# Output scale folded into w_down, residual in the output instruction, clip on GpSimd, merged scales, mixing matmuls in 32x32 array parts, mixing blocks from a table

### What does this kernel compute?

```python
W = weights[condition]                      # 64 batches, each picks one of 16 (32x32) matrices
y = einsum('bct,bcd->bdt', x, W)            # x: 64 x 32 x 512 float32
h = y.reshape(-1, 512).astype(bfloat16)     # 2048 rows of 512
# dynamic_quant(v, inv): xs = v * inv; scale = max(absmax(xs, row) / 127, 1e-8)
#                        q = clip(round(xs / scale), -127, 127)
qg, sg = dynamic_quant(h, inv_gate); qu, su = dynamic_quant(h, inv_up)
gate = (qg @ w_gate.T) * sg * s_wgate       # 512 -> 256
up   = (qu @ w_up.T)   * su * s_wup
inter = clip(silu(gate) * up, -10, 10).astype(bfloat16)
qi, si = dynamic_quant(inter, inv_inter)
out = x + ((qi @ w_down.T) * si * s_wdown).reshape(x.shape)   # 256 -> 512
```

### What does the change do?

The output's weight scale is multiplied into w_down at the start; the scaled matrix is split into three bf16 parts, so the down product of a tile has 6 matmuls of 512 columns instead of 2. The output instruction multiplies by the row's scale and adds x (the separate residual on GpSimd goes). The clip moves from VectorE to GpSimd. The scales of tile i's input and of tile i-3's intermediate are worked out by one pair of instructions. Tiles 0 and 1 take their mixing blocks from a table in SBUF, copied by VectorE and ScalarE; tiles 2 and 3 stay block-diagonal; from tile 4 on two tiles at a time are mixed by 32x32 matmuls, on blocks from 16 transfers and a second copy of x in another layout. The order of work on the engines changes with it.

```diff
@@ sync
             sp.dma_start(token_row[:, :], token.unsqueeze(0)).then_inc(row_in, 16)
+            for j in range(PER // 2):
+                sp.dma_start(table[j * C:(j + 1) * C, :, :], mix_w.rearrange("s c d -> c s d")).then_inc(table_in[j], 16)
             load(0)
             load(1)
-            sp.wait_ge(row_in, 16)
-            sp.wait_ge(mix_zero, 1)
-            for t in range(2):
-                for j in range(PER // 2):
-                    early_block(t, j)
+            sp.dma_start(down[PARTS][:, :].rearrange("p (b k) -> p b k", k=I),
+                         w_down.rearrange("(b p) k -> p b k", p=P)).then_inc(w_in[2], 16)
             load(2)
-            for j in range(PER):
-                early_block(2, j)
+            sp.wait_ge(picked_in, 16)
+            sp.dma_start(picked_dram, picked[:, :]).then_inc(picked_out, 16)
...
             sp.wait_ge(picked_out, 16)
...
             for j in range(PER):
-                sp.dma_start(mix_all[j * C:(j + 1) * C, EARLY:TILES, j * C:(j + 1) * C],
...
+                sp.dma_start(mix_first[j * C:(j + 1) * C, PICKED:FIRST, j * C:(j + 1) * C],
+                             picked_dram.rearrange("(k j) (c d) -> j c k d", j=PER, c=C)[j, :, PICKED:FIRST, :]
+                             ).then_inc(first_in, 16)
+            for r in range(PER):
+                for g in range(TILES // PER):
+                    b = (g * PER + r) * PER
+                    sp.dma_start(mix_late[r * C:(r + 1) * C, g, :, :],
+                                 picked_dram[b:b + PER, :].rearrange("j (c d) -> c j d", c=C)).then_inc(late_in, 16)
             sp.dma_start(inv_mid[:, :], inv_inter.partition_broadcast(P)).then_inc(mid_in, 16)
-            sp.dma_start(s_out[:, :], s_down.partition_broadcast(P)).then_inc(s_out_in, 16)
-            for t in range(4, 11):
-                load(t)
+            for t in range(4, 10):
+                load_late(t)
             for t in range(TILES):
+                if exists(t + FIRST):
+                    load(t + FIRST)
+                if exists(t + 10):
+                    load_late(t + 10)
                 store(t)
@@ gpsimd
+            def clip(t):
+                pool.wait_ge(inter_done, t + 1)
+                nc.gpsimd.tensor_scalar(clipped[t % 2][:, :], inter[t % 2][:, :], LIMIT, -LIMIT,
+                                        ALU.min, ALU.max).then_inc(clip_done, 1)
-            def residual(t):
...
-            load_weight(0, w_gate)
             diagonal(0, ident_bf16)
-            load_weight(1, w_up)
             pool.wait_ge(token_in, 16)
             pool.indirect_dma_start(picked[:, :], None, mix_w.rearrange("s c d -> s (c d)"),
...
+            load_weight(0, w_gate)
+            load_weight(1, w_up)
             diagonal(1, ident_f16)
-            for i in range(TILES + 7):
+            for i in range(TILES + 5):
                 if exists(i - 4):
                     smooth_mid(i - 4)
-                if exists(i - 7) and i - 7 < TILES - 1:
-                    residual(i - 7)
                 if exists(i):
                     smooth(i)
+                if exists(i - 3):
+                    clip(i - 3)
@@ scalar
+            for j in range(PER // 2, PER):
+                act.dma_start(table[j * C:(j + 1) * C, :, :], mix_w.rearrange("s c d -> c s d")).then_inc(table_in[j], 16)
...
+            act.dma_start(s_dn[:, :], s_down.rearrange("(b p) -> p b", p=P), allow_slow_non_contiguous=True).then_inc(s_dn_in, 16)
...
-            for i in range(TILES + 6):
+            for i in range(TILES + 7):
+                if exists(i - 2):
+                    quantise(i - 2)
                 if exists(i - 6):
                     qm_out(i - 6)
-                if exists(i - 2):
-                    quantise(i - 2)
                 if exists(i - 5):
                     quantise_mid(i - 5)
-                if exists(i - 3):
-                    gate_silu(i - 3)
                 if exists(i):
                     y_out(i)
                 if exists(i - 2):
                     q_out(i - 2)
+                if exists(i - 3):
+                    gate_silu(i - 3)
@@ vector
+            def place(t, j):
+                s = dve.value_load(token_row[0:1, t * PER + j:t * PER + j + 1], min_val=0, max_val=S - 1)
+                nc.vector.tensor_copy(mix_first[j * C:(j + 1) * C, t, j * C:(j + 1) * C],
+                                      table[j * C:(j + 1) * C, bass.ds(s, 1), :].rearrange("c o d -> c (o d)")
+                                      ).then_inc(placed_dve, 1)
-            def scale_in(t):
...
+            def scales(i):
+                first, last = (0 if exists(i) else 2), (3 if exists(i - LAG) else 2)
...
+                nc.vector.tensor_scalar(scale[:, i, first:last], maxima(i)[:, first:last], 1.0 / QMAX, LEAST_SCALE,
                                         ALU.mult, ALU.max).then_inc(scale_done, 1)
+                dve.wait_ge(scale_done, i + 1)
+                nc.vector.reciprocal(rscale[:, i, first:last], scale[:, i, first:last]).then_inc(rscale_done, 1)
             def down_out(t):
...
-                nc.vector.scalar_tensor_tensor(ffn[t % 2][:, :], o_ps[:, :], scale_m[:, t:t + 1], s_out[:, :],
-                                               ALU.mult, ALU.mult).then_inc(ffn_done, 1)
+                nc.vector.scalar_tensor_tensor(res[t % RES][:, :], o_ps[:, :], scale[:, t + LAG, 2:3],
+                                               x_sb[:, t * T:(t + 1) * T], ALU.mult, ALU.add).then_inc(res_done, 1)
+            def down_with_scale():          # down[0] = w_down * s_dn, 128x1024 f32, waits for w_down and s_dn
...
+            def down_rest(j):               # down[j] = down[j - 1] - its bf16 top half, 128x1024 f32
...
+            def down_weight_out(j):         # d_t[j] <- transposed part j, 128x1024 bf16
...
+            for t in range(PICKED):
+                for j in range(PER // 2):
+                    place(t, j)
+            down_with_scale()
             smooth_gate(0)
+            down_rest(1)
             amax_in(0)
-            scale_in(0)
+            scales(0)
+            down_rest(2)
...
@@ tensor
+            def mix_of_row_group(y, r, blocks, xs_of_group):
+                for j in range(PER):
+                    last = nc.tensor.matmul(y[j * C:(j + 1) * C, :], blocks[r * C:(r + 1) * C, j, :],
+                                            xs_of_group[r * C:(r + 1) * C, j, :], start=True, stop=True,
+                                            tile_position=(r * C, j * C))
+            def mix_pair(t):
+                if t == FIRST:
+                    pe.wait_ge(late_in, 16 * TILES)
+                for u in (t, t + 1):
+                    pe.wait_ge(x_late_in[u], 16)
+                pe.wait_ge(ybf_done, t)
+                for u in (t, t + 1):
+                    mix_of_row_group(y_ps[u % 2], u % PER, mix_late[:, u // PER, :, :],
+                                     x_late[:, u // PER - 1, :, :]).then_inc(y_done, 1)
...
-            def down_products(p, parts):
-                for j in range(parts):
+            def down_products(p):
+                for j in range(PARTS):
                     for c in range(IC):
...
-            for i in range(3, TILES + 6):
+            gate_up(0)
+            transpose_q(1)
+            down_weight(1)
+            for i in range(4, TILES + 7):
+                if exists(i) and i % 2 == 0:
+                    mix_pair(i)
                 if exists(i - 3):
                     gate_up(i - 3)
-                if exists(i):
-                    mix_in_batch(i)
                 if exists(i - 2):
                     transpose_q(i - 2)
```

More of the change, by code:

```diff
@@ L24, in adaln_ffn @@
     TC, IC = T // P, I // P
-    EARLY = 3
-    WARM_UP = 52
+    PICKED = 2
+    FIRST = PER
+    LAG = 3
+    WARM_UP = 16
     RES = 4
-    AHEAD = 4
     x_rows = x.rearrange("b c t -> (b c) t")
@@ L55, in adaln_ffn @@
         s_in = sb("s_in", [P, 2, I], F32)
-        s_out = sb("s_out", [P, T], F32)
-        raw = [sb(f"raw{j}", [P, 3, 1024], F32) for j in range(PARTS)]
-        w_t = [sb(f"w_t{j}", [P, 3, 1024], BF16) for j in range(PARTS)]
+        s_dn = sb("s_dn", [P, TC], F32)
+        raw = [sb(f"raw{j}", [P, 2, 1024], F32) for j in range(PARTS)]
+        down = [sb(f"down{j}", [P, 1024], F32) for j in range(PARTS + 1)]
+        w_t = [sb(f"w_t{j}", [P, 2, 1024], BF16) for j in range(PARTS)]
+        d_t = [sb(f"d_t{j}", [P, 1024], BF16) for j in range(PARTS)]
         ones = sb("ones", [P, 1], F32)
         rest = sb("rest", [P, 1024], F32)
-        rest_sums = sb("rest_sums", [P, 2], F32)
+        rest_sum = sb("rest_sum", [P, 1], F32)
         flag = sb("flag", [1, 1], F32)
-        mix_again = sb("mix_again", [P, P], F32)
+        mix_again = sb("mix_again", [P, PER, C], F32)
+        x_again = sb("x_again", [P, PER, T], F32)
         x_sb = sb("x_sb", [P, TILES * T], F32)
[L66 to L70, removed]
+        x_late = sb("x_late", [P, TILES // PER - 1, PER, T], F32)
```

(136 more changed lines are left out.)

212 lines of the change are left out of this document (95 added, 117 removed).

### What does the profiler show before the change?

The page is one execution under the profiler, slowest core; times in us unless marked ns, Lnnn a source line. Parts: engine busy times, 40 slices in busy tenths (PEclk is TensorE's granted clock), DMA queues, the critical chain, the costliest instruction groups (busy, mean ns, idle before and its releaser), DMA issues.

```text
span 95.5 us, 1583 instructions
## 1 busy us (share of the span) xinstructions
PE 57.8 (61%) x425; PEld 37.1 (39%) x430; DVE 72.2 (76%) x174; ACT 62.9 (66%) x113; POOL 67.6 (71%) x57
## 2 busy tenths in 40 slices
PE   0697487474946869568495774959657654226500
PEld 0696134362633545435364343634435332112000
DVE  4300037819899899999999999999999999993440
ACT  5000016847798998989989898898988975503100
POOL 5505067723875959999999999999999486557600
PEclk9999956999999999999999999999999999955555
DMA  0779739969541230527244270230202203022241
GB/s 34 227 283 385 187 109 263 258 82 316 217 114 13 103 110 3 141 79 214 72 163 136 84 210 29 93 117 0 110 0 110 91 22 113 1 109 110 110 167 59
DMA packets 8796, 12.05 MB, mean 126 GB/s; under 512 B 3026, under 2 KB 3922, under 8 KB 8786
## 3 DMA queue, kind: packets, MB, share of 16 engines
q1 hardware_dynamic: 7906, 10.08, 34.0%
q0 software_dynamic: 400, 1.31, 3.9%
q10 hardware_dynamic: 480, 0.54, 2.1%
HBM read 7.47 MB, written 4.46 MB: 125 GB/s over the span
## 4 chain that ended last, share of the span: by engine, by line
DVE 55%; DMA 18%; issue 9%; PE 8%; ACT 4%; SPq 1%; ACTq 0%; DVEq 0%; POOLq 0%
DVE y_ps L359 13%; DVE ffn L406 12%; DVE gu L373 10%; DMA inv_in<-in_L_ffn_inv_up 7%; DVE gu_ps L378 7%; DMA raw<-in_L_ffn_w_down 6%; DMA picked<-in_L_cond_weights,tokens 5%; DVE amax_m L390 4%; PE gu_ps L582 4%; PE o_ps L610 3%; ACT q_t L269 3%; DVE rscale L367 2%; DVE rest L414 1%; DVE rest_sums L418 1%; DVE scale_m L395 1%
## 5 line engine op out<-in xcount | busy, mean ns | idle before, releaser
L206 POOL TENSOR_TENSOR xs<-y_bf,inv_in 128x1024 f32<-128x1024 bf16 x15 | 32.1, 2141 | 8.3 <-ACT y_bf L255 7.7
L582 PE MATMUL gu_ps<-w_t,q_t 128*128 128x256 bf16 x128 | 16.7, 274 | 17.8 <-ACT q_t L269 17.8
L262 ACT ACTIVATE q<-xs,rscale 128x512 f32<-128x512 f32 x32 | 21.4, 724 | 1.0 <-DVE rscale L367 0.9
L222 POOL TENSOR_TENSOR res<-ffn,x_sb 128x512 f32<-128x512 f32 x15 | 19.1, 1271 | 2.7 <-DVE ffn L406 2.7
L359 DVE TENSOR_REDUCE y_ps<-xs 128x2 f32<-128x1024 f32 x16 | 19.5, 1219 | 1.9 <-POOL xs L204 1.1
L582 PEld LDWEIGHTS gu_ps<-w_t,q_t 128*128 128x128 bf16 x128 | 11.3, 98 | 21.4 <-ACT q_t L269 20.4
L560 PE MATMUL y_ps<-x_sb,mix_all 128*128 128x512 f32 x32 | 17.5, 630 | 2.8 <-DMA mix_all<-in_L_cond_weights 2.2
L255 ACT ACTIVATE y_bf<-y_ps 128x512 bf16<-128x512 f32 x16 | 9.3, 580 | 11.6 <-PE y_ps L560 11.6
L269 ACT ACTIVATE q_t<-qt_ps 128x1024 bf16<-128x1024 f16 x16 | 16.2, 1013 | 0.3 <-PE qt_ps L566 0.3
L215 POOL TENSOR_TENSOR xm<-clipped,inv_mid 128x256 f32<-128x256 bf16 x16 | 11.7, 733 | 3.6 <-DVE clipped L385 3.6
L406 DVE SCALAR_TENSOR_TENSOR ffn<-o_ps,scale_m,s_out 128x512 f32<-128x512 f32 x16 | 11.9, 743 | 2.8 <-PE o_ps L610 2.8
(11 more groups left out here) (40 smaller groups left out, 56.5 us busy)
## 6 DMA issues: line engine op xcount, KB each, us to landing
x_sb<-in_x SPq DMA_DIRECT2D x16, 256.0 KB, 3.9
out<-res SPq DMA_DIRECT2D x16, 256.0 KB, 2.0
raw<-in_L_ffn_w_gate POOLq DMA_DIRECT2D x1, 512.0 KB
raw<-in_L_ffn_w_up POOLq DMA_DIRECT2D x1, 512.0 KB
raw<-in_L_ffn_w_down SPq DMA_DIRECT2D x1, 512.0 KB, 5.6
inv_in<-in_L_ffn_inv_gate ACTq DMA_DIRECT2D x1, 256.0 KB, 4.2
inv_in<-in_L_ffn_inv_up ACTq DMA_DIRECT2D x1, 256.0 KB, 6.8
picked_dram<-picked SPq DMA_DIRECT2D x1, 256.0 KB, 3.2
```

Source lines behind the costliest of these rows:

```text
L206: nc.gpsimd.tensor_tensor(xs[t % 2][:, :, :], y_bf[t % 2][:, :].unsqueeze(1).to_broadcast([P, 2, T]), inv_in[:, :, :], ALU.mult).then_inc( ...
L222: nc.gpsimd.tensor_tensor(res[t % RES][:, :], ffn[t % 2][:, :], x_sb[:, t * T:(t + 1) * T], ALU.add).then_inc(res_done, 1)
L262: nc.scalar.activation(q[t % 2][:, m, :], xs[t % 2][:, m, :], ACT.Copy, bias=ROUND_TO_F16, scale=rscale[:, t, m:m + 1]).then_inc(q_done, 1)
L582: last = nc.tensor.matmul(gu_ps[p][:, m, :], q_t[p][:, m, c, :], w_t[j][:, m, c * I:(c + 1) * I], start=(j == 0 and c == 0), stop=(j == pa ...
```

### How long did it take before?

| | us |
|---|---|
| time, median of 3 runs (lowest, highest) | 98.93 (98.22, 99.86) |
| the profiled execution's own time | 97.45 |
| its span in the trace | 95.5 |
| busy: PE / PEld | 57.8 / 37.1 |
| busy: DVE | 72.2 |
| busy: ACT | 62.9 |
| busy: POOL | 67.6 |

### What was predicted before the run?

The prediction took VectorE to bound the steady stretch before the change and ScalarE after it. Its terms, -2.8 steady, +3.5 start, +1.4 and -0.7 tail, summed to +1.4, so 100.3 us, likely between 96.3 and 104.5.

### Faster or slower?

The edit cost 9.5% of the run time.

| | before | after |
|---|---|---|
| time, median (lowest, highest), 10 executions each, us | 98.82 (96.5, 103.39) | 107.0 (105.82, 110.14) |
| ratio, 95% interval | | 1.095 (1.085 to 1.106) |
| profiled execution, us; its span | 97.45; 95.5 | 109.59; 108.0 |
| busy PE / DVE / ACT / POOL, us | 57.8 / 72.2 / 62.9 / 67.6 | 72.3 / 69.7 / 63.4 / 56.5 |

The kernel became 9.5% slower.

What follows compares the result with a forecast made beforehand.

Steps and rivals of the forecast that it cites:

- Steady stretch: Middle tiles: the bound passes from VectorE to ScalarE, 3.87 us a tile, 0.2 less than before; 2.8 us gained over 14 tiles.
- Start: Way into tile 4's mix: tile 1's gate product near 28.7 us instead of 23.98, 4.7 later; 3.5 lost after backlog.
- The sixteen issues: Block transfers for tile 4 on, issued by one sequencer: about 7.6 us, from four such issues taking 1.90.
- the landing: Tile 4's second copy of x, after its issue: some 2.5 us to land, tile 4 mixed at about 28.2.
- The wait for the gathered blocks: Round trip through memory at the start: begins at 11.5 us and lets the block issues start at 14.7.
- The other terms: Rest of the start's sum: 1.9 us for tiles 2 and 3, about 1.5 us for the issues after the late blocks.
- The regained backlog: After the stall at tile 4: work piled up there wins back perhaps 1.2 us of the 4.7 lost.
- Tail: Last tiles: 1.4 us lost to six-matmul down products, less 0.7 for the residual that ended the chain.
- The strongest way to the other side: At the start: gather's indices land earlier, sixteen issues end about 4 us sooner, steady gain stays whole, giving 96.3 us.

### Why the forecast named the cause and undersized it

The main cause of the 9.5% is the late arrival of what the mix of tiles 4 and 5 needs. Sixteen small block transfers are issued one after the other, and only then the second copies of x, six in a row; tile 1's gate product, which stands behind that mix on TensorE, started at 36.65 us instead of 23.98. With only twelve of the sixteen issues moved behind the copies, the kernel took 99.15 us (lowest 97.4) instead of 107.0 (105.82); with the new mixing undone it took 99.9 (98.15). The kernel before took 98.82 (96.5). What stands between 99.15 and a gain is a start that remains 5.1 us later than before (tile 1's gate product at 29.05 us instead of 23.98). It uses up the 4.9 us that this kernel gains from there to the scaling of tile 15 (81.47 - 29.05 = 52.4 us, before 57.3).

Point by point:

- **Steady stretch, right.** The forecast passed the bound from VectorE to ScalarE and put a tile at 3.87 us. It measured 3.76 (before 4.07), with ScalarE busy 9.87 of 10 us. With a third of the down product's matmuls the period stayed at 3.76, so TensorE was not the bound. Between tile 1's gate product and the scaling of tile 15 the change gave 3.7 us, where 2.8 and 1.2 from work piled up, together 4.0, were forecast.
- **Start, mechanism right, size wrong; here the forecast failed.** It added up the wait for the gathered blocks, the sixteen issues, the issue of the copies and 2.5 us for their landing, and put tile 1's gate product at 28.7 us; it started at 36.65. The sixteen issues themselves were sized well (7.6 forecast, 7.54 measured). The step that failed most is the landing: the second of the two copies that the mix needs took 7.8 us instead of 2.5, 5.3 more. The wait for the gathered blocks added 1.7: the issues began at 16.43 instead of 14.7, because the gather, issued at 4.32, took 8.9 us and not the 4.8 of before. And from the start of the mix to the gate product 1.89 us passed where 0.5 was forecast: the idle TensorE had fallen to half clock, so the mix took 1.96 us instead of 1.09. The other terms were 0.4 too high; in all the gate product came 8 us later than forecast. Why a copy took 7.8 us is only in part known: six were in flight at 234 GB/s, and one at a time lands in 3.3 to 4.0; but when only two were issued together, ahead of the blocks, they too took 6.3 and 7.2.
- **The regained backlog, wrong.** 1.2 us were to come back from work piled up in the stall. The 14 tiles after it flowed at 3.83 us each (53.67 / 14), slower than the period of 3.76, and at 3.74 (52.42 / 14) where the stall was small: nothing came back. Moving the mix behind the products that were ready on TensorE gained 1.4 us in the median (3.0 in the lowest time): ScalarE too takes tiles in order, and its cast of tile 4 stands ahead of its copy for tile 2.
- **Tail, open.** It was to lose 1.4 us by the longer down product and to gain 0.7 by the residual that goes. In the profiled execution it grew by 3.5 us, with the clock at half and 3.7 us between outputs (100.09 to 103.80). In an execution of the kernel with only the mix moved on TensorE, in which the clock held, it was 14.3 us, as long as before (14.2). The two remainder parts of w_down, their preparation included, cost 1.7 us in the lowest times (97.4 with three parts, 95.72 with one) and 2.9 in the medians.
- **The strongest way to the other side** was an earlier end of the sixteen issues. The gather's indices did land earlier (gather issued at 4.32 us instead of 8.02), but the gather then took as much longer, the data was written out at 13.22 instead of 12.82, and the issues ended later than forecast.

In the total, -2.8 + 3.5 + 1.4 - 0.7, the steady stretch and the start had the right sign, but the 3.5 for the start should have been 12.7, and that alone took the time out of the range of 96.3 to 104.5.

What the remaining 5.1 us at the start are is shown in part. With the new mixing undone, and so without second copies of x, 4.3 of them remain (28.24 us). There the sequence of waits leads from the gather (4.32 to 13.42 us) over memory to the blocks of tile 2, which were fetched directly before; tile 2's mix starts at 21.00 us instead of 15.67, and the transposes of tile 0 stand behind it on TensorE. What earlier blocks alone would give back was not tested. The second and third pass of w_down on VectorE are not the limit (28.99 us without them, 29.05 with them). They may become it: the first quantising of tile 0, which waits for VectorE, starts at 18.90 us in the kernel with the mixing undone, at 17.45 without these two passes, and started at 15.76 before.

### What carries over to other kernels?

A list of transfers on one sequencer is a queue: put first what the next tile needs and give it a semaphore of its own. Four block transfers ahead of the copies brought 8.4 us in the lowest time; two copies ahead of the blocks brought 4.4, since they held up the blocks of an earlier tile. The landing of a lone transfer (here 3.3 to 4.0 us) is not its price among others (here 5.4 to 10.3). When loops on several engines take tiles in the same order, a late input also stops the tiles in work ahead of it (here tile 4 held tiles 1 and 2), and reordering one engine frees little. A saving per tile is worth the number of tiles times its size (here 14 times 0.3 us), so a few microseconds lost once in the start can take all of it.

### What did the runs show of the hardware?

- Eight float32 matmuls in 32x32 parts, which mix two tiles (16 records), took 1.09 us together at full clock; one tile's block-diagonal 128x128 float32 matmul took 1.02 us. Two tiles cost what one did. The Trainium skill, "TensorE: Matmul & The Clock Gate", Part 3 (Packing small matmuls), says that matmuls in different array parts run at the same time; this trace agrees: each record lasts 612 ns in the median, and sixteen of them fit in 1.09 us. It brought little here, where ScalarE is busy 9.87 of 10 us: with block-diagonal mixing the scaling of tile 15 began at 81.68 us, with the pairs and the four blocks first at 81.47.
- A gather of the same size took 4.8 us issued at 8.02 us, behind the loads of w_gate and w_up, and 8.9 us issued at 4.32 us, ahead of them. Other loads around it changed too, so what lengthened it is not shown.
- TensorE's clock fell to half (1.2 GHz) in the 8.57 us in which it had nothing to do, and again in the tail of the profiled execution, where the outputs came 3.7 us apart; in the profiled execution of the kernel with the four blocks first it held there, and they came 2.45 us apart.
